# The second pair of weights of a recommendation tower's first product, loaded and split later

**Profiler page.** How to read it: one execution, slowest core, us unless ns; L and a number is a source line. 1 busy time by engine, 2 the same in 40 slices (tenths; PEclk the granted TensorE clock), 3 DMA queues, 4 the chain that set the end, 5 groups by cost and what they waited for, 6 DMA issues and landing times.

```text
span 534.6 us, 6207 instructions
## 1 busy us (share of the span) xinstructions
PE 528.5 (99%) x2419; PEld 440.0 (82%) x2419; DVE 397.2 (74%) x379; ACT 229.5 (43%) x253; POOL 241.7 (45%) x195
## 2 busy tenths in 40 slices
PE   8989999999999999999999999999999999999998
PEld 8978888888888888888888888888888878888885
DVE  4868799976878797855968887867873894694742
ACT  3536344665457543535364354223223623222422
POOL 5353818258415887582544758354452740000000
PEclk9999999999999999999999999999999999999999
DMA  7996878479495958865654545878885789332200
GB/s 193 339 261 93 160 224 191 127 135 185 131 309 163 208 134 155 153 145 93 160 157 132 181 133 161 315 257 301 314 259 195 241 291 252 130 118 80 80 1 0
DMA packets 38048, 95.64 MB, mean 179 GB/s; under 512 B 4534, under 2 KB 5174, under 8 KB 38018
## 3 DMA queue, kind: packets, MB, share of 16 engines
q0 software_dynamic: 20480, 54.74, 40.8%
q1 hardware_dynamic: 17250, 40.40, 23.3%
q10 hardware_dynamic: 288, 0.09, 0.1%
HBM read 93.12 MB, written 2.10 MB: 178 GB/s over the span
## 4 chain that ended last, share of the span: by engine, by line
PE 93%; DVE 2%; ACT 2%; DMA 2%; issue 1%; POOL 0%; POOLq 0%; ACTq 0%; DVEq 0%
PE mm L541 30%; PE mm L543 30%; PE mm L542 30%; PE mm L557 2%; DMA fld<-table,field_rows_i 2%; PE mm L552 1%; ACT acc L852 1%; DVE fld L1127 0%; DVE x_lo L931 0%; DVE w_lo L918 0%; ACT w_hi L748 0%; PE mm L728 0%; POOL fld L457 0%; DVE fld L1134 0%; DVE fld L1018 0%
## 5 line engine op out<-in xcount | busy, mean ns | idle before, releaser
L541 PE MATMUL mm<-x_hi,w_hi 128*128 128x512 f32 (+1 forms) x760 | 293.1, 386 | 2.1 <-DVE w_lo L918 0.8
L543 PE MATMUL mm<-x_hi,w_lo 128*128 128x512 f32 (+1 forms) x760 | 292.3, 385 | 0.0
L542 PE MATMUL mm<-x_lo,w_hi 128*128 128x512 f32 (+1 forms) x760 | 292.3, 385 | 0.0
L541 PEld LDWEIGHTS mm<-x_hi,w_hi 128*128 128x128 f32 x760 | 142.8, 188 | 31.6 <-issue 1.4
L542 PEld LDWEIGHTS mm<-x_lo,w_hi 128*128 128x128 f32 x760 | 142.8, 188 | 28.4
L543 PEld LDWEIGHTS mm<-x_hi,w_lo 128*128 128x128 f32 x760 | 142.8, 188 | 28.3
L457 POOL DMA_INDIRECT nat<-table,quarter_rows x96 | 131.3, 1367 | 65.6 <-DVE fld L992 38.5
L748 ACT ACTIVATE w_hi<-w_ring 128x1024 fp32r<-128x1024 f32 x69 | 73.1, 1062 | 181.3 <-PE mm L543 177.0
L918 DVE TENSOR_TENSOR w_lo<-w_ring,w_hi 128x1024 fp32r<-128x1024 f32 x69 | 84.2, 1220 | 71.8 <-ACT w_hi L748 71.7
L457 POOL DMA_INDIRECT fld<-table,field_rows_i x32 | 45.8, 1432 | 47.6 <-DVE fld L1127 34.8
L992 DVE STREAM_TRANSPOSE fld<-nat 128x1024 f32<-128x1024 f32 x24 | 51.7, 2153 | 0.7 <-DMA nat<-table,quarter_rows 0.7
(11 more groups left out here) (114 smaller groups left out, 299.6 us busy)
## 6 DMA issues: line engine op xcount, KB each, us to landing
w_ring<-Wa SPq DMA_DIRECT2D x24, 512.0 KB, 4.4
w_ring<-Wo SPq DMA_DIRECT2D x24, 512.0 KB, 4.7
w_ring<-Wn SPq DMA_DIRECT2D x16, 512.0 KB, 4.9
w_sum<-Wn POOLq DMA_DIRECT2D x12, 512.0 KB, 6.0
w_sum<-Wa POOLq DMA_DIRECT2D x12, 512.0 KB, 7.3
w_ring<-Wt SPq DMA_DIRECT2D x5, 512.0 KB, 3.6
w_sum<-Wn SPq DMA_DIRECT2D x4, 512.0 KB, 6.2
w_ring<-Wn POOLq DMA_DIRECT2D x4, 512.0 KB, 9.0
```

The lines of the kernel that those rows point to most:

```text
L541: pe.matmul(bank, wh, xh, start=first, stop=False, skip_group_check=True)
L542: pe.matmul(bank, wh, xl, start=False, stop=False, skip_group_check=True)
L543: return pe.matmul(bank, wl, xh, start=False, stop=last, skip_group_check=True)
```

**Starting point.**

| what | value |
|---|---|
| time, median of 3 runs | 535.41 us (534.71 to 536.58) |
| the profiled execution's own time | 536.42 us |
| its span in the profile | 534.6 us |
| PE busy | 528.5 us (99%) |
| DVE busy | 397.2 us (74%) |
| ACT busy | 229.5 us (43%) |
| chain that ended last, PE | 93% |
| ScalarE split of one weight pair (L748, from the ring) | 1062 ns mean |
| VectorE split of one weight pair (L918, from the ring) | 1220 ns mean |
| load of a weight pair of Wn to the ring, page's median | 4.9 us to landing |

**Task.**

```python
e = jnp.stack([tbl_0[ids[:, 0]], ..., tbl_7[ids[:, 7]]], axis=1)
x_not = jnp.take(e, not_idx, axis=1)                      # not_idx = [2, 3]
t = jnp.tanh(jax.nn.relu(x_not @ Wn1 + bn1) @ Wn2 + bn2)
iv = e.at[:, not_idx, :].set(t)
def pair_fuse(pairs, W1, b1, W2, b2):
    v = jnp.concatenate([iv[:, pairs[:, 0]], iv[:, pairs[:, 1]]], axis=-1)
    return jax.nn.relu(v @ W1 + b1) @ W2 + b2
z = (and_out.sum(axis=1) + or_out.sum(axis=1) + remaining_fields) / count
h = jnp.maximum(jnp.concatenate([z, dense_ctx], 1) @ W_top1 + b_top1, 0.0)
y = jnp.maximum(h @ W_top2 + b_top2, 0.0) @ W_top3
```

**Change tried.** The load of the first product's second pair of weights now waits until the rows of batch tile 1 have landed. ScalarE splits this pair behind the high parts of batch tiles 0 and 1, ahead of batch tile 2's. VectorE splits it behind the low parts of batch tiles 0 and 1, ahead of the run of setup operations.

```diff
                 for p in range(KP[n]):
+                    if n == NOT1 and p == 1:
+                        sp.wait_ge(rows_in[1], 16)
                     load_plain(pair(n, 0, p), weight_block(n, 0, 0, p))
                 if n == NOT1:
                     sp.wait_ge(rows_in[BT - 1], 16)
...
             split_w(0)
-            split_w(1)
             for bt in range(BT):
+                if bt == 2:
+                    split_w(1)
                 act.wait_ge(transposed, bt + 1)
                 act.activation(first_x(x_hi, bt), first_turned(bt), ACT.Copy).then_inc(x_hi_ready, 1)
...
             dve.tensor_copy(rows_i[:, :, 2], rows_f[:, :, 1]).then_inc(rows_ready, 1)
             split_w(0)
-            split_w(1)
...
             first_lo(0)
             first_lo(1)
+            split_w(1)
             dve.tensor_copy(field_rows_i[:, :, :], ids_f).then_inc(rows_ready, 1)
```

**Effect.** Slower: a run takes 0.71% more time than it did.

The kernel became slower: 539.87 us (median of six runs, 538.61 to 540.93) against 535.76 us; the ratio is 1.0071, with an interval of 1.0051 to 1.0090. That is about 3.8 us by the ratio and 4.1 us between the medians.

The account below looks back on a forecast made before the run. It took TensorE's warm-up, then VectorE's long setup run, as the bounds. The late load and splits would end that run 2.8 us late, nearly all reaching the end: 538.1 us, range 536.4 to 540.2.

Parts of the forecast that it names:

- the path: Kernel start: the late load delays the weight splits, VectorE's setup run and the copy heading the chain to TensorE's matmul; 2.8 us.
- the sum: Kernel start: rows at 9.2, load landing near 14.1, splits near 15.2 and 16.4, setup run ending near 26.4 us.
- the load: Second weight pair of the first product: 4.9 us by the page's median, 6.8 us in the crowded stretch.
- No earlier start: TensorE's start: transposes follow the 50 warm-up matmuls, ending at 10.05 us, without a gap, so earlier rows only wait.
- the rows of batch tile 1: Gather before the moved load: issued until 6.56 us, its rows were to land at 9.2 us.
- the end of VectorE's split: Second weight pair on VectorE, ahead of the setup run: split to end near 16.4 us.
- the copy behind the run: Behind VectorE's setup run of about 10 us: run to end near 26.4 us, against 23.6.
- What reaches the end: After the start: TensorE is 99% busy, so nearly all of the 2.8 us delay reaches the kernel's end.
- The lower clock: TensorE: a long wait might lower its clock; no size given.
- The way to no slowdown: Kernel start: rows by 8 us, load 4.4 us, run about 1 us late, 536.4 us; within 0.3% had chance 0.20.

**Why the prediction was right.**

It forecast 538.1 us, within 536.4 to 540.2, and slower, by 2.7 us; 539.87 us were measured, 3.8 to 4.1 us over the kernel before. The direction and the path were right; one term of the sum, the load, was too small.

**The cause.** VectorE's long run of small setup operations has no time to spare on the path to TensorE's next products: in the kernel before it ended at 23.33 us, as late as the transposes (23.41 us) for which the next copy waits. The change put this run behind a split whose weights arrive late. In the profile after, VectorE stands idle for 3.06 us in front of that split, the run starts at 17.06 instead of 12.84 us, and the matmul that waits behind it starts at 33.57 instead of 30.18 us; these 3.4 us are most of the 4.0 us by which the span grew. Two runs bear it out from both sides. With the late load kept and VectorE's split put behind ten of the setup operations, the hole shrank to 0.62 us and the kernel took 537.14 us, 2.7 us less than the changed kernel. With nothing changed but a wait of 2.35 us in front of the setup run, the kernel before went from 535.82 to 537.98 us. A lower clock is not the cause: the changed kernel's three executions with a mean granted clock of 1.000 took 538.61 to 540.39 us, and the three at 0.997 took 539.30 to 540.93 us.

**No earlier start.** The prediction said that rows which land sooner cannot help, as the transposes follow the 50 warm-up matmuls without a gap. They did: the warm-up ended at 9.99 us after, against 10.05 us before, and the first product started at 13.00 us, against 13.06 us.

**The sum.** It put the rows of batch tile 1 at 9.2 us (they set the load free at 9.23), the load at 4.9 us (5.58 from the rows' landing to ScalarE's start), the end of VectorE's split at 16.4 us (about 17.1) and the copy behind the run at 26.4 us (27.00). The only term clearly too small was the load, by 0.7 us: the prediction took the page's median of the whole kernel, 4.9 us, though the median of the first 30 us, in which the gathers run too, was 6.8 us. The real load, 5.6 us to landing, lay between the two, and near the 5.7 us that the same load took in the kernel before.

**What reaches the end.** The prediction let nearly all of the delay reach the end, since TensorE is busy 99% of the time afterwards. All of the 3.4 us did; the span grew by 0.6 us more, most of it one longer wait of TensorE about 100 us before the end (0.9 instead of 0.4 us), which the prediction did not have and whose cause stays open. The lower clock that it feared from a long wait of TensorE did not come in the profile, which shows 1.00 throughout with waits of 1.91 and 1.73 us.

**The other side.** The way to no slowdown needed the rows by 8 us and a load of 4.4 us without the other load's traffic. The rows were there at 9.23 us and the load took 5.58 us: taking the second load out of the first microseconds did not make the gathers land soon enough for that.

**What each half does alone.** With the splits in their new place and the load early, the kernel took 536.0 us (ratio 1.0022, interval 1.0000 to 1.0045): the new place alone costs little or nothing, as the copy behind the setup run came only 0.6 us later, counted from the warm-up's end. With the load late and the splits in their old place, ahead of the rows, it took 543.32 us, since then the row splits waited for the weights too, TensorE waited 5.8 us and went on at half its clock for some 5 us. So the splits' new place is better than the old one once the load is late; it is the late load, with VectorE's whole run behind it, that costs.

An engine that stands before a wait does none of the later work in its program, though the setup operations needed no weights. The Trainium skill, PSUM — Partial Sum Buffer, section "Engine vs sequencer instructions", says that the queues of ScalarE, VectorE and GpSimd are strictly first in, first out; by that rule the hole had to appear, and the trace agrees with its 3.06 us.

**What to carry to other kernels.**

Before an operation is put behind a later transfer, ask what stands behind it in the same engine's program: that work waits too, whether it needs the data or not. If a late operand must be split in the middle of a run of independent small operations, place the split where the operand arrives (0.62 us of waiting here) and not where it reads well (3.06 us). A transfer that was early and harmless is worth delaying only if something ends sooner for it; here the first weight split did begin sooner (5.31 instead of 6.14 us), but TensorE's start hung on the warm-up.

**What the hardware showed that was not expected.**

The warm-up's length differs between executions. The same 50 transposes took 8.43, 8.37, 7.51 and 7.16 us in four of the profiles. In each they begin slowly (5 to 8 in a microsecond) and end faster (11 or 12), and what differs is when the pace changes, though the granted clock reads 1.00 throughout. Where the chain leads through the warm-up, as in the kernel before, with the splits moved alone and with the hole alone, two profiles can be compared at the start only by times counted from the warm-up's end. Where it leads through the late load, the warm-up's length does not enter that chain.

A lower clock can follow short waits, but need not. In the profiled execution with VectorE's split behind the setup operations, TensorE waited 1.28 us and 0.73 us with three matmuls between, then went on, and its clock fell to 0.50 (1.2 GHz) just behind (columns as above):

```profile
30.00:31.00 1.00, 0.39 (x2) 1.00 1.02 358
...
31.50:32.00 0.50, 0.50 (x3) 0.50 0.98 283
...
35.00:36.00 1.00, 1.00 (x11) 1.00 0.95 139
```

That execution took 538.87 us and another with a mean clock of 0.997 took 537.62 us; the five at 1.000 took 536.56 to 537.15 us. In the profile of the changed kernel the waits at the same place were 1.73 and 0.73 us, longer in all, and the clock stayed at 1.00; so what decides is not shown. A mean clock of 0.997 stood in 2 of 22 runs of the kernel before and in 3 of 6 of the changed one. The Trainium skill, TensorE: Matmul & The Clock Gate, section "What's actually happening", names 1.2 and 2.4 GHz as the clock's two levels; the stretches at 0.50 and 1.00 agree.
